# The first attention's threshold: ranks and comparisons moved to GpSimd as subtractions, ties counted one head earlier, one scatter per group

## Chip, cores and metric

The kernel runs on one core of a Trainium2 chip. The metric is the device time of one launch in microseconds (us). Engines: PE is TensorE, DVE is VectorE, ACT is ScalarE, POOL is GpSimd, SP is SyncE, which here only issues transfers.

## What is computed

Two transformer layers on x of 8 x 256 x 128, 16 heads of 8. Layer 0 has a sparse attention, then a mixture of 16 experts; layer 1 has an attention with rotary positions, then an MLP. The change touches the attention of layer 0 only:

```python
U = 27                                              # int(5 * log(256))
scores = jnp.einsum('bhqd,bhkd->bhqk', Q, K) / math.sqrt(D)
thresh = jax.lax.top_k(scores, U)[0][..., -1:]      # the 27th largest of 256, ties counted
scores = jnp.where(scores < thresh, -jnp.inf, scores)
attn = jax.nn.softmax(scores, axis=-1)
```

For each query row of each head the 27th largest of 256 scores is wanted, and smaller scores are dropped ahead of the softmax.

## The kernel before, in words

**Stages.** Projections of layer 0 (to about 40 us), the first attention (about 40 to 565 us), routing and experts (to about 690 us), projections and attention of layer 1, the MLP.

**The first attention.** It runs over 32 groups ("it" = 2h + p; p is the half of each double buffer), each four heads of one batch element; a head (j = 0 to 3) has 256 x 256 scores, as 2 tiles of 128 queries (qt). One pass over the four heads is called a step. Each engine has its own order, written out by hand, in which the stages of several groups are interleaved; engines meet at semaphores.

For a head: TensorE makes the scores (scores0, L959), ScalarE copies them to s_sb (save_scores, L673), VectorE takes the 8 largest with MAX8 (list_first, L1263). ScalarE takes the sign of score against the eighth largest, with its sum in side (signs, L661). TensorE rebuilds the scores in a PSUM bank with the listed ones pushed far down (rebuild, L971), VectorE lists the next 8 (list_second, L1274), and signs and rebuild are done again into the second bank. list_third (L1281) takes 8 more from it, leave_third (L1287) writes the bank without them to rest by MATCH_REPLACE (a MATCH_VALUE_LOAD is ahead of each), and list_last (L1293) takes the last 8 from rest. The first list_last of a head increments third_read, on which TensorE's next second rebuild waits, as it writes the same bank (L975). In VectorE's step (L1370 to L1429) at head j stand list_first of the head before, list_second of two heads before and the third and last lists of three heads before.

**The threshold** is found once per group k = it - 1, in VectorE's step at j = 3, where all four lists are there. A set with ties is taken out of the rebuilt scores together, so the kernel counts how many scores each list stands for. count_ties (L1301), sum_ties (L1308), rank_lists (L1313), rank_second (L1320), find_short (L1325, two comparisons with the constants in need), leave_short (L1333: candidates short of their rank get -2^100) and choose (L1339: the largest left is the threshold), one at a time between the instructions of the lists, each waiting for the one before by thr_step.

**GpSimd** (serve0, L495) does per step: the masks of group it - 2 (masks, L422: 8 TENSOR_SCALAR with is_lt against thr; the first waits for thr_done, each head also for the turned scores of the group before); split_peaks of group it - 1 (L446, four small operations in a row); stage_v (L434, waits for TensorE's product with the values of group it - 3). Ahead of some steps stands rstd (L402), behind some route_slots (L466, nine small operations) and scatter (L486, four indirect transfers of rows to the experts' buffer), for each of three chunks at steps 18, 26 and 34; in the first steps also add_bias and leave (L416).

**TensorE** (L1058) at head j: scores0; turned_scores of group it - 2 (L1001), which waits for the masks; first rebuild of the head before; second rebuild of two heads before; at j = 1 the product with the values; at j = 3 turn_peaks (L1023). **ScalarE** (L681) at head j: one exponential, signs(0), signs(1), save_scores; at j = 3 save_pkT (L653), which waits for turn_peaks. save_scores also waits until the masks of two groups before have read the buffer (L678).

At three steps (OUT_AT, L268: 12, 20, 28) VectorE adds the projected attention of a chunk and takes row statistics behind j = 3 (add_attention, L1492); three steps on it does the routing picks (L1453).

Of the kernel before, what the change touches and what calls it, by code (L numbers as in the profile page):

```python
# [12 lines left out]
P = 128  # L13
# [39 lines left out]
def build(nc, x, w0, bqk0, bv0, bo0, gate, w1, w2, w5, bqk1, bv1, bo1, ffw1, ffb1, ffw2, ffb2,  # L53
          ident_d, cos_d, sin_d, triu_d, rev_d, spill_d, sel_d, out):

    with ExitStack() as ctx:
# [62 lines left out]
        cand = sb("cand", [P, UT, CANDS])  # L119
        need = sb("need", [P, CANDS])  # L120
        thr = sb("thr", [P, 2, UT])
# [57 lines left out]
        third_read, last_done = sem("third_read"), sem("last_done")  # L179
        thr_step, thr_done = sem("thr_step"), sem("thr_done")  # L180
        masked = sem("masked")
# [216 lines left out]
        def _(pool):  # L398
# [23 lines left out]
            def masks(h, p, j):  # L422
# [9 lines left out]
                ins.then_inc(masked, 1)  # L432

            def stage_v(L, it):  # L434

                b, g = it // GROUPS, it % GROUPS
                if it is not first:
                    pool.wait_ge(pv_done[L], it)
                nc.gpsimd.tensor_copy(  # L439
                    v_st[:, :, :, 0:HV],  # L440
                    v_all[:, bass.ds(b * KT, KT), bass.ds(g, 1), :].rearrange("p t a (j d) -> p t (a j) d", d=HV),
                ).then_inc(v_staged[L], 1)
# [42 lines left out]

            def scatter(c):  # L486

                if c == 0:
                    pool.wait_ge(zeroed, 16)
                pool.wait_ge(slots_ready, c + 1)  # L490
                for t in range(c * CH, (c + 1) * CH):
                    pool.indirect_dma_start(dispatched[:, :], bass.IndirectOffsetOnAxis(slot_idx[:, t:t + 1], 0),
                                            xn_all[:, t, :], None).then_inc(scattered, 16)

            def serve0():  # L495

                def step(h, p):
                    s, k = back(h, p, 2), back(h, p, 1)
                    if live(s[0]):
                        for j in range(JH):  # L500
                            masks(*s, j)
                    if live(k[0]):
                        split_peaks(0, *k)
                    if live(s[0]):
                        stage_v(0, 2 * s[0] + s[1])

                for it in range(ITERS + 3):
                    if it - 1 in OUT_AT:
                        rstd(1, OUT_AT[it - 1])
                    step(it // 2, it % 2)  # L510
                    if it - 6 in OUT_AT:
                        route_slots(OUT_AT[it - 6])
                        scatter(OUT_AT[it - 6])
                    if it < CHUNKS:
                        add_bias(0, it, bo_b[0])
                    if it in PARTS_AT and PARTS_AT[it][1] < PARTS - 1:
                        leave(0, *PARTS_AT[it])
# [41 lines left out]
            route_slots(CHUNKS - 1)  # L559
            scatter(CHUNKS - 1)  # L560
            for r in range(RING):
# [663 lines left out]
        def _(dve):  # L1225
# [75 lines left out]
            def count_ties(h, p):  # L1301

                it = 2 * h + p
                dve.wait_ge(last_done, JH * it + JH)
                nc.vector.tensor_tensor(same[:], lists(p)[:, :, 0:2, :], lists(p)[:, :, 0:2, 7:8].to_broadcast([P, UT, 2, 8]), ALU.is_equal)\
                    .then_inc(thr_step, 1)

            def sum_ties(h, p):  # L1308

                dve.wait_ge(thr_step, 6 * (2 * h + p) + 1)  # L1310
                nc.vector.tensor_reduce(ties[:], same[:], AX_X, ALU.add).then_inc(thr_step, 1)

            def rank_lists(h, p):  # L1313

                it = 2 * h + p
                dve.wait_ge(thr_step, 6 * it + 2)
                nc.vector.scalar_tensor_tensor(out=rank[:].rearrange("p u r -> p (u r)"), in0=ties[:].rearrange("p u r -> p (u r)"), scalar=float(SEQ - 8),
                                               in1=side[:, p].rearrange("p u r -> p (u r)"), op0=ALU.add, op1=ALU.subtract).then_inc(thr_step, 1)

            def rank_second(h, p):  # L1320

                dve.wait_ge(thr_step, 6 * (2 * h + p) + 3)
                nc.vector.tensor_tensor(rank[:, :, 1], rank[:, :, 1], rank[:, :, 0], ALU.subtract).then_inc(thr_step, 1)

            def find_short(h, p):  # L1325

                dve.wait_ge(thr_step, 6 * (2 * h + p) + 4)
                nc.vector.tensor_tensor(short[:, :, 0:8], rank[:, :, 0:1].to_broadcast([P, UT, 8]),
                                        need[:, 0:8].unsqueeze(1).to_broadcast([P, UT, 8]), ALU.is_lt)
                nc.vector.tensor_tensor(short[:, :, 8:CANDS], rank[:, :, 1:2].to_broadcast([P, UT, CANDS - 8]),  # L1330
                                        need[:, 0:CANDS - 8].unsqueeze(1).to_broadcast([P, UT, CANDS - 8]), ALU.is_lt).then_inc(thr_step, 1)

            def leave_short(h, p):  # L1333

                dve.wait_ge(thr_step, 6 * (2 * h + p) + 5)
                nc.vector.scalar_tensor_tensor(out=cand[:], in0=short[:], scalar=-OUT_OF_REACH, in1=top[:, p, :, 7:KEEP],
                                               op0=ALU.mult, op1=ALU.add).then_inc(thr_step, 1)

            def choose(h, p):  # L1339

                it = 2 * h + p
                if since(h, p, 2):
                    dve.wait_ge(masked, JH * (it - 1))
                dve.wait_ge(thr_step, 6 * it + 6)
                nc.vector.tensor_reduce(thr[:, p], cand[:], AX_X, ALU.max).then_inc(thr_done, 1)  # L1345
# [24 lines left out]
            def attention0():  # L1370
                def lists0(h, p, j):
# [11 lines left out]
                    if count:  # L1383
                        count_ties(*k)
                    if j == 2 and live(t[0]):
                        reciprocals(0, 2 * t[0] + t[1])
                    if live(second_list[0]):
                        list_second(*second_list)
                    if picked is not None:
                        route_pick(picked, 2 * j + 1)  # L1390
                    if count:
                        sum_ties(*k)
                    if j == 2 and live(t[0]):
                        contexts(0, 2 * t[0] + t[1])
                    if leave:
                        list_third(*last_lists)
                    if count:
                        rank_lists(*k)
                    if leave:
                        leave_third(*last_lists, 0)  # L1400
                    if count:
                        rank_second(*k)
                    if leave:
                        leave_third(*last_lists, 1)
                    if count:
                        find_short(*k)
                    if leave:
                        list_last(*last_lists, 0)
                    if count:
                        leave_short(*k)  # L1410
                    if leave:
                        list_last(*last_lists, 1)
                    if count:
                        choose(*k)

# [95 lines left out]
            for i in range(CANDS):  # L1511
                nc.vector.memset(need[:, i:i + 1], float(TOPU - i))
            normalize(0, 1)
# [151 lines left out]
```

## Time and profile before

| | us |
|---|---|
| median of 3 runs | 927.92 (925.8 to 929.47) |
| the profiled execution, its own time | 935.35 |
| its span, first to last instruction | 933.5 |
| VectorE busy in the span | 706.4 (76%) |
| TensorE | 698.3 (75%) |
| ScalarE | 576.7 (62%) |
| GpSimd | 432.6 (46%) |

A timeline row reads: start in us, duration in us, engine, line of the kernel, operation, out<-in with shapes, count ("x2": two in a row, merged), and in brackets how long the engine had been idle ahead of it and who released it. Instructions of an engine overlap a little: the next one starts before the duration of the one before is over.

### The profile page before, as it was taken

Reading aid. Unit: us, or ns where it says so; the run is one execution under the profiler, and the core shown is the slowest. Engines: PE = TensorE matmul, PEld = TensorE weight load, DVE = VectorE, ACT = ScalarE, POOL = GpSimd, SP = SyncE. Lnnn points to the kernel's source line nnn. Section 1 sums busy time; section 2 is a strip of 40 time slices with the busy share of each in tenths; the row PEclk is TensorE's granted clock in tenths of the full one; section 3 lists DMA queues with packets and bytes.
Section 4 is the critical chain, followed back from the end, with each engine's and each line's share of the span. In section 5 each row is a group of like instructions: output and inputs, shape, how many; then the busy total and the mean of one; then the engine's idle time right before and its main releaser. Section 6 shows DMA issues by size and latency. Waiting matters only on the chain.

```text
span 933.5 us, 17798 instructions
## 1 busy us (share of the span) xinstructions
PE 698.3 (75%) x4889; PEld 404.7 (43%) x4936; DVE 706.4 (76%) x2398; ACT 576.7 (62%) x1693; POOL 432.6 (46%) x739
## 2 busy tenths in 40 slices
PE   6567778787677776877787765297365999998877
PEld 3233434344344444444344433297133544454545
DVE  6599999999999999999999993145475555555452
ACT  5577878888687887777877872022143656565521
POOL 3255646474564764636565366240755423241130
PEclk9798988989899998899988998599597999999989
DMA  2233010010000100100010101162102222221001
GB/s 77 74 122 101 22 41 17 18 39 14 27 30 19 38 26 26 31 17 24 21 50 24 41 29 58 39 201 66 45 29 75 75 74 74 73 86 58 1 12 34
DMA packets 46952, 44.96 MB, mean 48 GB/s; under 512 B 4748, under 2 KB 34444, under 8 KB 46872
## 3 DMA queue, kind: packets, MB, share of 16 engines
q1 hardware_dynamic: 44568, 37.74, 13.0%
q0 software_dynamic: 2304, 6.29, 2.3%
q8 instruction: 33, 0.54, 0.2%
q14 instruction: 47, 0.39, 0.1%
HBM read 33.01 MB, written 11.01 MB: 47 GB/s over the span
## 4 chain that ended last, share of the span: by engine, by line
DVE 39%; PE 21%; DMA 11%; ACT 8%; issue 8%; POOL 6%; SPq 6%; POOLq 0%; DVEq 0%; ACTq 0%
DVE rest L1290 8%; DVE top L1285 6%; DMA ring<-parts_d 6%; DVE top L1271 6%; DVE top L1278 6%; DVE top L1296 5%; ACT sign L669 5%; SPq L330 4%; DMA parts_d<-hT 2%; PE ps L1045 2%; PE ps L978 2%; PE ps L1169 2%; SPq L318 2%; PE ps L926 2%; POOL xn_all L572 2%
## 5 line engine op out<-in xcount | busy, mean ns | idle before, releaser
L431 POOL TENSOR_SCALAR drop<-s_sb,thr 128x256 bf16<-128x256 f32 x256 | 230.6, 920 | 164.6 <-DVE thr L1345 164.5
L669 ACT ACTIVATE sign<-s_sb,top 128x256 bf16<-128x256 f32 x512 | 253.3, 496 | 44.8 <-DVE top L1271 43.3
L978 PE MATMUL ps<-sign,far_b 128*128 128x512 bf16 x209 | 86.2, 412 | 87.3 <-DVE top L1296 69.3
L1353 DVE TENSOR_REDUCE row_max<-ps 128x4 f32<-128x1024 f32 x64 | 78.3, 1224 | 57.6 <-PE ps L998 55.8
L979 PE MATMUL ps<-ones_b,low_b 128*128 128x512 bf16 x256 | 104.1, 407 | 17.6 <-ACT sign L669 15.5
L1010 PE MATMUL ps<-pkT,sel 128*128 128x512 bf16 x256 | 102.2, 399 | 19.3 <-ACT pt_sb L650 11.3
L1271 DVE MAX8 top<-s_sb 128x8 f32<-128x256 f32 x256 | 95.5, 417 | 19.5 <-ACT s_sb L679 19.1
L1290 DVE MATCH_REPLACE8 rest<-top,ps 128x256 f32<-128x256 f32 x256 | 105.6, 420 | 0.0
L983 PE MATMUL ps<-ring 128*128 128x256 bf16 x512 | 104.9, 289 | 0.0
L1013 PE MATMUL ps<-ring 128*128 128x256 bf16 (+1 forms) x512 | 104.0, 286 | 0.0
L1296 DVE MAX8 top<-rest 128x8 f32<-128x256 f32 x256 | 99.3, 421 | 0.0
L1285 DVE MAX8 top<-ps 128x8 f32<-128x256 f32 x256 | 96.8, 422 | 3.1 <-PE ps L983 3.0
L1278 DVE MAX8 top<-ps 128x8 f32<-128x256 f32 x256 | 95.6, 417 | 1.9 <-PE ps L983 1.9
L669 ACT ACTIVATION_READ_ACCUMULATOR sign<-s_sb,top 128x1 f32 x512 | 95.6, 187 | 0.0
L978 PEld LDWEIGHTS ps<-sign,far_b 128*128 128x128 bf16 x256 | 26.1, 102 | 135.3 <-ACT sign L669 67.5
L983 PEld LDWEIGHTS ps<-ring 128*128 128x128 bf16 x512 | 52.8, 103 | 69.6 <-issue 15.9
L679 ACT ACTIVATE s_sb<-ps 128x512 f32<-128x512 f32 x128 | 73.7, 576 | 6.7 <-PE ps L968 5.3
L659 ACT ACTIVATE pkT<-ps 12x256 bf16<-12x256 f32 x64 | 23.7, 370 | 86.8 <-PE ps L1032 86.7
L650 ACT ACTIVATE pt_sb<-ps 128x512 f32<-128x512 f32 x128 | 71.9, 587 | 4.7 <-PE ps L1013 4.4
L439 POOL COPY v_st<-v_all 128x72 f32<-128x72 f32 (+1 forms) x64 | 16.1, 251 | 126.6 <-PE ps L1045 126.6
L650 ACT ACTIVATE e_sb<-ps 128x512 f32<-128x512 f32 x128 | 71.7, 586 | 4.9 <-PE ps L1019 3.4
L1013 PEld LDWEIGHTS ps<-ring 128*128 128x128 bf16 (+1 forms) x512 | 51.4, 100 | 37.7 <-issue 9.4
(160 smaller groups left out, 1276.4 us busy)
## 6 DMA issues: line engine op xcount, KB each, us to landing
ring<-parts_d SPq DMA_DIRECT2D x192, 48.0 KB
ring<-parts_d SPq DMA_DIRECT2D x64, 144.0 KB
parts_d<-hT SPq DMA_DIRECT2D x96, 64.0 KB, 2.5
ring<-in_w SPq DMA_DIRECT2D x16, 256.0 KB, 3.0
ring<-in_w POOLq DMA_DIRECT2D x16, 256.0 KB, 3.9
dispatched<-zero_rows SPq DMA_DIRECT2D x1, 1280.0 KB, 8.3
xg<-dispatched SPq DMA_DIRECT2D x4, 320.0 KB, 5.1
expert_out<-y_sb SPq DMA_DIRECT2D x16, 80.0 KB, 2.4
```

The costliest lines, as they stand in the source:

```text
L431: ins = nc.gpsimd.tensor_scalar(drop[:, j, qt, :], s_sb[:, p, u, :], thr[:, p, u:u + 1], None, ALU.is_lt)
L650: nc.scalar.activation(pt1[p][:, j].rearrange("p a n -> p (a n)"), ps[:, 4 + j % 2, :], ACT.Exp, scale=SCALE)\
L669: ins = nc.scalar.activation(sign[:, r, j % 2, qt, :], s_sb[:, p, u, :], ACT.Sign, scale=-1.0, bias=top[:, p, u, 8 * r + 7:8 * r + 8], acc ...
L978: nc.tensor.matmul(out, far_b[:], sign[:, r, j % 2].rearrange("p q n -> p (q n)"), start=True, stop=False, skip_group_check=True)
L979: nc.tensor.matmul(out.rearrange("p (a n) -> p a n", n=P), low_b[:], ones_b[:].unsqueeze(1).to_broadcast([P, JH, P]), start=False, stop=Fa ...
L983: mm = nc.tensor.matmul(out[:, qt * SEQ:(qt + 1) * SEQ], q[:, qt * P:(qt + 1) * P], k, start=False, stop=(qt == KT - 1), skip_group_check= ...
L1013: mm = nc.tensor.matmul(out[:, kt * SEQ:(kt + 1) * SEQ], k[:, kt * P:(kt + 1) * P], q, start=False, stop=(L == 1 and kt == KT - 1), skip_g ...
L1271: ins = nc.vector.max(top[:, p, u, 0:8], s_sb[:, p, u, :])
L1278: ins = nc.vector.max(top[:, p, KT * j + qt, 8:16], ps_rebuilt[0][:, qt * SEQ:(qt + 1) * SEQ])
L1285: nc.vector.max(top[:, p, KT * j + qt, 16:24], ps_rebuilt[1][:, qt * SEQ:(qt + 1) * SEQ]).then_inc(last_step[j], 1)
L1290: nc.vector.match_replace(rest[:, qt, :], top[:, p, KT * j + qt, 16:24], ps_rebuilt[1][:, qt * SEQ:(qt + 1) * SEQ], NEG)\
L1296: nc.vector.max(top[:, p, KT * j + qt, 24:32], rest[:, qt, :]).then_inc(last_done if qt else third_read, 1)
```

## The change

On VectorE: rank_lists, rank_second and find_short go. count_ties and sum_ties move from j = 3 to j = 2 of the same step, behind list_third and behind the first leave_third, and wait for the second lists only. leave_short stands in j = 3 behind list_first, waits for GpSimd's short_done and becomes a plain addition; choose stands behind list_second. On GpSimd, at the end of each step: rank_lists and find_short as five operations: ranks of 16 elements, second rank of 8, two subtractions of 64 and 136 elements, and over all 200 a tensor_scalar (is_lt 0, times -2^100). need has a second row, as SEQ - 8 is now taken into the constants. scatter issues one of its four transfers per step, in four steps.

```diff
-        need = sb("need", [P, CANDS])
+        need = sb("need", [P, 2, CANDS])
...
+            def rank_lists(h, p):
+
+                it = 2 * h + p
+                pool.wait_ge(ties_done, it + 1)
+                pool.wait_ge(signs_done[1], JH * it + JH)
+                nc.gpsimd.tensor_tensor(rank[:], ties[:], side[:, p], ALU.subtract).then_inc(rank_step, 1)
+                pool.wait_ge(rank_step, 4 * it + 1)
+                nc.gpsimd.tensor_tensor(rank[:, :, 1], rank[:, :, 1], rank[:, :, 0], ALU.subtract).then_inc(rank_step, 1)
+
+            def find_short(h, p):
+
+                it = 2 * h + p
+                if since(h, p, 1):
+                    pool.wait_ge(cand_done, it)
+                nc.gpsimd.tensor_tensor(short[:, :, 0:8], rank[:, :, 0:1].to_broadcast([P, UT, 8]),
+                                        need[:, 0, 0:8].unsqueeze(1).to_broadcast([P, UT, 8]), ALU.subtract).then_inc(rank_step, 1)
+                pool.wait_ge(rank_step, 4 * it + 2)
+                nc.gpsimd.tensor_tensor(short[:, :, 8:CANDS], rank[:, :, 1:2].to_broadcast([P, UT, CANDS - 8]),
+                                        need[:, 1, 0:CANDS - 8].unsqueeze(1).to_broadcast([P, UT, CANDS - 8]), ALU.subtract).then_inc(rank_step, 1)
+                pool.wait_ge(rank_step, 4 * it + 4)
+                nc.gpsimd.tensor_scalar(short[:], short[:], 0.0, -OUT_OF_REACH, ALU.is_lt, ALU.mult).then_inc(short_done, 1)
...
-            def scatter(c):
-
-                if c == 0:
+            def scatter(c, n):
+
+                if c == 0 and n == 0:
                     pool.wait_ge(zeroed, 16)
                 pool.wait_ge(slots_ready, c + 1)
-                for t in range(c * CH, (c + 1) * CH):
-                    pool.indirect_dma_start(dispatched[:, :], bass.IndirectOffsetOnAxis(slot_idx[:, t:t + 1], 0),
-                                            xn_all[:, t, :], None).then_inc(scattered, 16)
+                t = c * CH + n
+                pool.indirect_dma_start(dispatched[:, :], bass.IndirectOffsetOnAxis(slot_idx[:, t:t + 1], 0),
+                                        xn_all[:, t, :], None).then_inc(scattered, 16)
...
+                    if live(k[0]):
+                        rank_lists(*k)
+                        find_short(*k)
+
+                for it in range(ITERS + 6):
                     if it - 1 in OUT_AT:
                         rstd(1, OUT_AT[it - 1])
                     step(it // 2, it % 2)
                     if it - 6 in OUT_AT:
                         route_slots(OUT_AT[it - 6])
-                        scatter(OUT_AT[it - 6])
+                    for n in range(CH):
+                        if it - 6 - n in OUT_AT:
+                            scatter(OUT_AT[it - 6 - n], n)
...
             def count_ties(h, p):
 
                 it = 2 * h + p
+                dve.wait_ge(second_done, JH * it + JH)
+                nc.vector.tensor_tensor(same[:], lists(p)[:, :, 0:2, :], lists(p)[:, :, 0:2, 7:8].to_broadcast([P, UT, 2, 8]), ALU.is_equal)\
+                    .then_inc(same_done, 1)
+
+            def sum_ties(h, p):
+
+                dve.wait_ge(same_done, 2 * h + p + 1)
+                nc.vector.tensor_reduce(ties[:], same[:], AX_X, ALU.add).then_inc(ties_done, 1)
+
+            def leave_short(h, p):
+
+                it = 2 * h + p
                 dve.wait_ge(last_done, JH * it + JH)
-                nc.vector.tensor_tensor(same[:], lists(p)[:, :, 0:2, :], lists(p)[:, :, 0:2, 7:8].to_broadcast([P, UT, 2, 8]), ALU.is_equal)\
-                    .then_inc(thr_step, 1)
-
-            def sum_ties(h, p):
-
-                dve.wait_ge(thr_step, 6 * (2 * h + p) + 1)
-                nc.vector.tensor_reduce(ties[:], same[:], AX_X, ALU.add).then_inc(thr_step, 1)
-
-            def rank_lists(h, p):
-
-                it = 2 * h + p
-                dve.wait_ge(thr_step, 6 * it + 2)
-                nc.vector.scalar_tensor_tensor(out=rank[:].rearrange("p u r -> p (u r)"), in0=ties[:].rearrange("p u r -> p (u r)"), scalar=float(SEQ - 8),
-                                               in1=side[:, p].rearrange("p u r -> p (u r)"), op0=ALU.add, op1=ALU.subtract).then_inc(thr_step, 1)
-
-            def rank_second(h, p):
-
-                dve.wait_ge(thr_step, 6 * (2 * h + p) + 3)
-                nc.vector.tensor_tensor(rank[:, :, 1], rank[:, :, 1], rank[:, :, 0], ALU.subtract).then_inc(thr_step, 1)
-
-            def find_short(h, p):
-
-                dve.wait_ge(thr_step, 6 * (2 * h + p) + 4)
-                nc.vector.tensor_tensor(short[:, :, 0:8], rank[:, :, 0:1].to_broadcast([P, UT, 8]),
-                                        need[:, 0:8].unsqueeze(1).to_broadcast([P, UT, 8]), ALU.is_lt)
-                nc.vector.tensor_tensor(short[:, :, 8:CANDS], rank[:, :, 1:2].to_broadcast([P, UT, CANDS - 8]),
-                                        need[:, 0:CANDS - 8].unsqueeze(1).to_broadcast([P, UT, CANDS - 8]), ALU.is_lt).then_inc(thr_step, 1)
-
-            def leave_short(h, p):
-
-                dve.wait_ge(thr_step, 6 * (2 * h + p) + 5)
-                nc.vector.scalar_tensor_tensor(out=cand[:], in0=short[:], scalar=-OUT_OF_REACH, in1=top[:, p, :, 7:KEEP],
-                                               op0=ALU.mult, op1=ALU.add).then_inc(thr_step, 1)
+                dve.wait_ge(short_done, it + 1)
+                nc.vector.tensor_tensor(cand[:], short[:], top[:, p, :, 7:KEEP], ALU.add).then_inc(cand_done, 1)
 
             def choose(h, p):
 
                 it = 2 * h + p
                 if since(h, p, 2):
                     dve.wait_ge(masked, JH * (it - 1))
-                dve.wait_ge(thr_step, 6 * it + 6)
+                dve.wait_ge(cand_done, it + 1)
                 nc.vector.tensor_reduce(thr[:, p], cand[:], AX_X, ALU.max).then_inc(thr_done, 1)
...
                         route_place(placed, j)
                     if count:
-                        count_ties(*k)
+                        leave_short(*k)
                     if j == 2 and live(t[0]):
                         reciprocals(0, 2 * t[0] + t[1])
                     if live(second_list[0]):
                         list_second(*second_list)
+                    if count:
+                        choose(*k)
                     if picked is not None:
                         route_pick(picked, 2 * j + 1)
-                    if count:
-                        sum_ties(*k)
                     if j == 2 and live(t[0]):
                         contexts(0, 2 * t[0] + t[1])
                     if leave:
                         list_third(*last_lists)
-                    if count:
-                        rank_lists(*k)
+                    if j == 2 and live(k[0]):
+                        count_ties(*k)
                     if leave:
                         leave_third(*last_lists, 0)
-                    if count:
-                        rank_second(*k)
+                    if j == 2 and live(k[0]):
+                        sum_ties(*k)
                     if leave:
                         leave_third(*last_lists, 1)
-                    if count:
-                        find_short(*k)
-                    if leave:
                         list_last(*last_lists, 0)
-                    if count:
-                        leave_short(*k)
-                    if leave:
                         list_last(*last_lists, 1)
-                    if count:
-                        choose(*k)
...
             for i in range(CANDS):
-                nc.vector.memset(need[:, i:i + 1], float(TOPU - i))
+                nc.vector.memset(need[:, 1, i:i + 1], float(TOPU - i))
+                if i < 8:
+                    nc.vector.memset(need[:, 0, i:i + 1], float(TOPU - i - (SEQ - 8)))
```

## Rows read from the trace of the kernel before

**Rows 1.** Busy time by stretch: us, PE, PEld, DVE, ACT, POOL (counts), PEclk, DMA share, GB/s
```profile
100.00:560.00 460.00, 346.14 (x2477) 189.85 (x2518) 444.44 (x1684) 362.38 (x1189) 254.12 (x398) 0.93 0.09 28
```
**Rows 2.** Waits of VectorE, 58 to 565 us: us in total, times, longest
```profile
DVE top L1271 <- ACT s_sb L679: 10.8, 26, 1.0
```
**Rows 3.** Timeline of VectorE: end of j = 2, then j = 3 of one step
```profile
446.83 0.08 DVE L1290 MATCH_VALUE_LOAD rest<-top,ps 128x8 f32 x1
...
449.41 0.28 DVE L1311 TENSOR_REDUCE ties<-same 128x16 f32<-128x128 f32 x1
449.59 0.76 DVE L1285 MAX8 top<-ps 128x8 f32<-128x256 f32 x2
450.26 0.17 DVE L1317 SCALAR_TENSOR_TENSOR rank<-ties,side 128x16 f32<-128x16 f32 x1
450.34 0.09 DVE L1290 MATCH_VALUE_LOAD rest<-top,ps 128x8 f32 x1
...
450.74 0.17 DVE L1323 TENSOR_TENSOR rank<-rank 128x8 f32<-128x8 f32 x1
450.81 0.10 DVE L1290 MATCH_VALUE_LOAD rest<-top,ps 128x8 f32 x1
...
451.21 0.23 DVE L1328 TENSOR_TENSOR short<-rank,need 128x64 f32<-128x64 f32 x1
451.35 0.30 DVE L1330 TENSOR_TENSOR short<-rank,need 128x136 f32<-128x136 f32 x1
451.55 0.43 DVE L1296 MAX8 top<-rest 128x8 f32<-128x256 f32 x1
451.89 0.36 DVE L1336 SCALAR_TENSOR_TENSOR cand<-short,top 128x200 f32<-128x200 f32 x1
452.16 0.43 DVE L1296 MAX8 top<-rest 128x8 f32<-128x256 f32 x1
452.50 0.35 DVE L1345 TENSOR_REDUCE thr<-cand 128x8 f32<-128x200 f32 x1
452.75 0.76 DVE L1271 MAX8 top<-s_sb 128x8 f32<-128x256 f32 x2
```
**Rows 4.** Timeline of all engines, the same step and the next
```profile
452.13 0.38 PE L978 MATMUL ps<-sign,far_b 128*128 128x512 bf16 x1 [1.50 <-DVE top L1296]
...
453.19 0.37 ACT L659 ACTIVATE pkT<-ps 12x256 bf16<-12x256 f32 x1 [1.96 <-PE ps L1032]
...
455.91 0.57 ACT L679 ACTIVATE s_sb<-ps 128x512 f32<-128x512 f32 x1
...
456.58 0.75 DVE L1271 MAX8 top<-s_sb 128x8 f32<-128x256 f32 x2 [0.30 <-ACT s_sb L679]
```
**Rows 5.** Groups of GpSimd by shape: busy us, mean ns of one, idle before, releaser
```profile
L431 POOL TENSOR_SCALAR drop<-s_sb,thr 128x256 bf16<-128x256 f32 x256 | 230.6, 920 | 164.6 <-DVE thr L1345 164.5
...
L414 POOL TENSOR_TENSOR x_sb<-x_sb,bo_sb 128x512 f32<-128x512 f32 x8 | 10.1, 1266 | 1.2 <-DVE v_all L1251 1.2
```
**Rows 6.** Timeline of GpSimd: small operations, the staging of values, the masks
```profile
329.41 0.20 POOL L476 TENSOR_TENSOR rs<-rs,spill 128x4 f32<-128x4 f32 x1
329.69 0.20 POOL L478 TENSOR_TENSOR rs<-rs 128x4 f32<-128x4 f32 x1
329.85 0.20 POOL L479 TENSOR_TENSOR rs<-rs 128x4 f32<-128x4 f32 x1
...
446.08 0.25 POOL L439 COPY v_st<-v_all 128x72 f32<-128x72 f32 x1 [0.81 <-PE ps L1045]
...
452.95 6.31 POOL L431 TENSOR_SCALAR drop<-s_sb,thr 128x256 bf16<-128x256 f32 x7 [6.62 <-DVE thr L1345]
```
**Rows 7.** Timeline behind a set of scatters: its last transfer, and VectorE in the next step
```profile
335.63 0.95 POOL L492 DMA_INDIRECT dispatched<-xn_all,slot_idx  x1 [0.30 <-issue]
...
341.65 0.76 DVE L1285 MAX8 top<-ps 128x8 f32<-128x256 f32 x2 [0.52 <-PE ps L983]
```
**Rows 8.** Timeline of GpSimd in a step with an addition: masks behind the root
```profile
238.23 5.41 POOL L431 TENSOR_SCALAR drop<-s_sb,thr 128x256 bf16<-128x256 f32 x6
```

More of the change, by code:

```diff
@@ L179, in build @@
         third_read, last_done = sem("third_read"), sem("last_done")
-        thr_step, thr_done = sem("thr_step"), sem("thr_done")
+        same_done, ties_done, rank_step, short_done = sem("same_done"), sem("ties_done"), sem("rank_step"), sem("short_done")
+        cand_done, thr_done = sem("cand_done"), sem("thr_done")
         masked = sem("masked")
@@ L505, in step @@
                         stage_v(0, 2 * s[0] + s[1])
-                for it in range(ITERS + 3):
+                    if live(k[0]):
+                        rank_lists(*k)
+                        find_short(*k)
+                for it in range(ITERS + 6):
                     if it - 1 in OUT_AT:
@@ L559, in _ @@
             route_slots(CHUNKS - 1)
-            scatter(CHUNKS - 1)
+            for n in range(CH):
+                scatter(CHUNKS - 1, n)
             for r in range(RING):
```

## The prediction

> **What bounds the kernel now.** I read first the stretches of the span. In the first attention VectorE is busy 97% of the time, TensorE 75%, ScalarE 79%, GpSimd 55% [rows 1]. The change touches only this attention, a pipeline over 32 groups of four heads (a step each; four heads, j = 0 to 3). So it looks as if every VectorE instruction taken away shortened the span. The second view, the waits of VectorE, says otherwise: 26 times in 32 steps it waits in list_first for ScalarE's copy of the scores, up to 1.0 us, 10.8 us together [rows 2]; with smaller waits for TensorE about 16 us in all. The timeline shows where in a step that wait lies and what it hangs on.
>
> Third, VectorE's own order in the last head (j = 3) of a step [rows 3]. Instructions overlap, so I count an instruction from its start to the next one's start. Sum of ties 0.18; ranks 0.08; second rank 0.07; the two comparisons 0.14 and 0.20; the candidates 0.27; the choice of the threshold 0.25. Two MAX8 take 0.67, a match-replace with its load 0.40.
>
> Fourth, the chain across engines behind the same head [rows 4]. list_last starts at 451.55 [rows 3]. Its end frees the bank: TensorE starts the second rebuild at 452.13, then turns the peaks; ScalarE, idle for 1.96 us, copies them at 453.19, does one exponential, four signs, and the scores at 455.91; VectorE can start list_first at 456.58, after waiting 0.30. From 451.55 to 456.58 are **5.03 us, set by this chain**; VectorE's own work in them is 4.73, of which 0.27 (candidates) and 0.25 (choice) belong to the threshold. This is the section to watch: what leaves it on VectorE does not shorten it.
>
> **The change, part by part.**
> *Removed from VectorE.* Ranks, second rank, both comparisons: 0.08 + 0.07 + 0.14 + 0.20 = 0.49 us per step. The candidates become an addition of the same 200 elements; I leave them at 0.27 (the row of 136 elements with two inputs takes 0.20, of 200 elements 0.27 [rows 3], so the length decides). If VectorE alone set the pace, that would be 32 x 0.49 = 15.7 us saved.
>
> *Moved on VectorE.* The count and the sum of ties go from j = 3 to j = 2 of the same step. Candidates go to right behind list_first of j = 3 and the choice behind list_second, that is ahead of list_last. In the chain's section that takes 0.52 out of 4.73 us of VectorE work, and the section stays 5.03: its wait grows from 0.30 to about 0.82. The other section (from list_first of j = 1 to the first list_last of j = 3) loses 0.49 and gains 0.52: **+0.03**. So of the 0.49 nothing is left in an ordinary step.
>
> *Added on GpSimd, and the new wait.* GpSimd now does in a row: a subtraction of 16 elements, one of 8, one of 64, one of 136, and a comparison with a multiplication on 200. VectorE waits for its end (short_done) at the candidates, and in order behind that wait stand list_second, the choice, list_third and the rest of the head, for which TensorE, ScalarE and the masks wait. Let S be the start of the sum of ties, between the two match-replaces of j = 2.
> VectorE reaches the candidates at S + 0.18 (sum) + 0.40 (second match-replace) + 0.67 (list_last twice) + 0.67 (list_first twice) = S + 1.92.
> GpSimd: the sum takes 0.28 [rows 3]; a mask starts 0.10 after the end of the threshold (452.50 + 0.35 to 452.95) [rows 3, 6], so it starts at S + 0.38. Small operations take 0.20, and one that waits for the one before starts 0.28 after it, one that doesn't 0.16 [rows 6]. A two-input operation of 512 elements takes 1.27 [rows 5], from 0.20 at 8 elements: 2.1 ns an element, so 64 take 0.32 and 136 take 0.47 (estimates). Starts: ranks S + 0.38, second rank + 0.66, first comparison + 0.82, second + 1.10 (in order, it overlaps the end of the one before by 0.04), its end + 1.57, the last operation + 1.65, as it waits.
> The last operation has no row. Nearest is the mask, the same kind of instruction with the same comparison: 920 ns for 256 elements [rows 5], 2.9 ns an element above 0.20, so 0.76 for 200. From below: a copy of 72 elements takes 0.25 us [rows 6], about 0.8 ns an element above 0.20, so 0.36. From above: if the multiplication costs as much again as the comparison, 0.20 + 2 x 0.56 = 1.32. I take 0.76, by the nearest row. The end is S + 2.41, VectorE goes on 0.08 later: S + 2.49. **The stall is 0.57 us per step**; by the bounds 0.17 and 1.13; and if the whole chain on GpSimd were 0.6 shorter, none.
> The Trainium skill (GPSIMD Engine Reference, Engine selection) says that on GpSimd an operation with one input runs at roughly line rate, and only two-input ones about 2x slower than on VectorE. By that rule the stall would lie near the lower bound. The mask's 2.9 ns an element does not agree with it for a comparison; what it would make of the time is rival B.
> Is GpSimd free at S? Its masks start 1.40 us after list_last and take 7.2 us; then the peaks and the staging of values follow, which ends at 446.08 + 0.25 = 446.33 [rows 6]. The second match-replace of j = 2 starts at 446.83 [rows 3]; with the count of ties moved ahead of it, S would lie at about 447.0, 0.7 us later. So yes, by 0.7 us.
>
> *Earlier masks.* The threshold is now chosen 1.7 us ahead of list_last instead of 0.95 behind it. TensorE gets the drops about 2.7 us earlier in the step. But the chain above does not go through the masks in an ordinary step: the signs wait for none of them, and the scores' copy at 455.91 waits for the first two, which end at about 454.8 (452.95 + 2 x 0.92) already. Worth nothing there. In the three steps with an addition of the projected attention, GpSimd takes the root for the norm first and the masks start late (238.23) [rows 8]; there the masks gate the copy, everything is counted from the addition behind the choice, and so the 0.49 is really saved: -0.49 + 0.57 = +0.08 each.
>
> *Scatters, one per group.* Now four indirect transfers in a row (0.95 + 0.30, about 1.3 us each) keep GpSimd until 336.58, some 1.4 us after the threshold could have started the masks, and VectorE then waits, 0.52 in one place, for TensorE [rows 7]. It happens in two steps inside the attention. With one scatter per step this goes, though slot numbers and the first scatter now stand behind the ranks and ahead of the masks (nine operations of 0.28 or less, then a transfer of 1.3 with its gap, some 4 us, against 1.5 us that candidates, list_second and choice take): the masks then start about 1.5 us after list_last, as in an ordinary step now, and no longer 2.8. About -0.7 each, -1.4. The third set lies behind the attention, as before. The later scatters (1.3 us) fit into the 1.5 us.
>
> *Setup.* Eight more memsets of one column, 0.1 us, beside VectorE's waits for the input. Nothing.
>
> *Sum.* 23 ordinary steps x (0.03 + 0.57) = +13.8; three with an addition, +0.2; three in which routing picks fill the chain's section on VectorE (some 0.15 saved in each), +1.4; the three first and last steps, whose pipeline is not full, +0.5; scatters -1.4. Together **+14.5 us**. The profiled execution took 935.35 us (span 933.5); it would take 950. The median of the runs, 927.92, is 7.4 lower; the same sum on it gives **942 us**.
>
> **The rivals.**
> *B: GpSimd is in time, or nearly.* With the last operation at the copy's pace (0.36) the stall is 0.17: 23 x 0.20 + 3 x (-0.32) + 0.4 - 1.4 = +3, 931 us; with no stall at all 0.7 - 1.5 - 0.4 - 1.4 = -3, 925 us. For it: the new instruction has immediate scalars, where the mask reads its threshold from memory and writes bf16. Against it: the mask's row. The Trainium skill's sentence on one-input operations (GPSIMD Engine Reference, Engine selection) speaks for it. Chance 0.28. A measurement here can tell some 0.5% (4.6 us) from no change, so this counts as the same.
> *C: faster.* VectorE sets the pace and the chain of 5.03 us gives way: if the peaks' copy and the signs were not bound to list_last of j = 3, for instance because the rebuild starts earlier, the 0.49 would be saved in each step. 32 x 0.49 = 15.7, plus scatters 1.4: 911 us without a stall; with a stall of 0.17, 916. It decides where the stall is under 0.35 and the wait in list_first does not grow. For it: VectorE's 97%. Against it: the wait of 0.30 in 26 of 32 steps. Chance 0.14.
> *D: much slower.* Comparison and multiplication cost twice the mask: a stall of 1.13, 23 x 1.16 + 3 x 0.64 + 3 x 1.0 - 1 = +31, 959 us. Chance 0.10.
> *E: the change does nothing on the chip,* as the routing or a later stage takes up the difference: the stages behind the attention start with its end and work off a fixed chain, so they only shift. Counted in B.
>
> **How the numbers follow.** Forecast 0.48; its own range, with the last operation between 0.55 and 0.95, is 936 to 948. B 0.28, C 0.14, D 0.10. The range over the cases from B to the near half of D is 924 to 954. Faster by over 0.5%: C with a bit of B, 0.15. Slower: the forecast, D and a little of B, 0.58. Same: 0.27.
>
> **What would show it.** In the changed profile: VectorE idle before the candidates' addition, released by GpSimd's last operation, about 0.6 us 32 times (18 us); the five operations of GpSimd 2.0 us from first start to last end, the last 0.76; VectorE's wait in list_first of j = 1 grown from 0.30 to 0.8; list_last of j = 3 to that list_first still 5.0 us; masks starting ahead of list_last; the ordinary step about 0.6 us longer than now. Wrong if the last operation takes under 0.4 us, if VectorE does not wait at the candidates, or if the section of 5.03 us shrinks.

## The result and the profile after

The changed kernel takes 963.9 us (median of 4 runs, 956.4 to 969.5) against 927.3 before: ratio 1.0375 (95% interval 1.0331 to 1.0419), **36.6 us slower**. The prediction said 942, range 924 to 954: the sign was right, the size missed by more than half. The profiled execution of the changed kernel took 959.64 us (span 957.8) against 935.35.

VectorE's waits in the first attention, changed kernel (columns as in [rows 2]):

```profile
DVE top L1300 <- ACT s_sb L708: 24.5, 27, 1.5
DVE cand L1347 <- POOL short L455: 18.6, 31, 1.2
DVE rs L1469 <- ACT logits L656: 2.6, 3, 0.9
DVE top L1307 <- PE ps L1012: 2.6, 3, 1.7
DVE top L1314 <- PE ps L1012: 2.1, 5, 0.5
```

Both waits that the prediction named are there: the candidates wait for GpSimd in every step, and the wait in list_first that was 10.8 us [rows 2] is 24.5. GpSimd's groups by shape, columns as in [rows 5]:

```profile
L432 POOL TENSOR_SCALAR drop<-s_sb,thr 128x256 bf16<-128x256 f32 x256 | 231.3, 922 | 28.7 <-DVE thr L1355 28.3
L455 POOL TENSOR_SCALAR short<-short 128x200 f32<-128x200 f32 x32 | 28.4, 889 | 3.0
...
L452 POOL TENSOR_TENSOR short<-rank,need 128x136 f32<-128x136 f32 x32 | 13.5, 422 | 0.0
...
L449 POOL TENSOR_TENSOR short<-rank,need 128x64 f32<-128x64 f32 x32 | 9.6, 300 | 0.0
```

An ordinary step of the changed kernel, timeline of all engines, from the sum of ties (its start is the prediction's S, 454.90) to list_first of j = 1:

```profile
454.90 0.27 DVE L1340 TENSOR_REDUCE ties<-same 128x16 f32<-128x128 f32 x1
...
455.25 0.22 POOL L440 TENSOR_TENSOR rank<-ties,side 128x16 f32<-128x16 f32 x1 [1.06 <-DVE ties L1340]
...
456.15 0.73 DVE L1300 MAX8 top<-s_sb 128x8 f32<-128x256 f32 x2
...
456.48 0.89 POOL L455 TENSOR_SCALAR short<-short 128x200 f32<-128x200 f32 x1
...
457.47 0.37 DVE L1347 TENSOR_TENSOR cand<-short,top 128x200 f32<-128x200 f32 x1 [0.59 <-POOL short L455]
...
458.43 0.34 DVE L1355 TENSOR_REDUCE thr<-cand 128x8 f32<-128x200 f32 x1
...
458.87 7.22 POOL L432 TENSOR_SCALAR drop<-s_sb,thr 128x256 bf16<-128x256 f32 x8 [1.50 <-DVE thr L1355]
...
460.15 0.74 DVE L1325 MAX8 top<-rest 128x8 f32<-128x256 f32 x2
...
461.77 0.37 ACT L688 ACTIVATE pkT<-ps 12x256 bf16<-12x256 f32 x1 [1.65 <-PE ps L1061]
...
465.16 0.75 DVE L1300 MAX8 top<-s_sb 128x8 f32<-128x256 f32 x2 [0.71 <-ACT s_sb L708]
```

GpSimd's chain runs from 455.25 to 457.37, VectorE goes on at S + 2.57 (predicted S + 2.49), the masks start ahead of list_last (460.15), and from list_last to list_first of j = 1 are 5.01 us, as in [rows 3, 4]. So the ordinary step changes in the way that was forecast, and by a little more: 16.48 us instead of 15.75, +0.73 where the prediction had +0.60. What the prediction did not have is in an earlier step of the same kernel:

```profile
210.17 0.89 POOL L455 TENSOR_SCALAR short<-short 128x200 f32<-128x200 f32 x1
...
211.13 1.15 POOL L421 TENSOR_TENSOR rope_t<-qk_all,hT 128x512 f32<-128x512 f32 x1
211.16 1.35 DVE L1347 TENSOR_TENSOR cand<-short,top 128x200 f32<-128x200 f32 x1 [0.59 <-POOL short L455]
```

The same addition of 200 elements takes 1.35 us instead of 0.37 while a subtraction of 512 elements (leave) runs on GpSimd. VectorE's idle time does not show it, as the instruction counts as busy: the waits of VectorE are the same in these steps as in others, only the step is 17.46 us long instead of 16.48. It is so in 13 of 32 steps, ten times 1.35 us (leave) and three times 1.46 (add_bias).

### The profile page after: what moved, and what is told of

The parts are those of the page before. It is cut to its first block, busy times and chain, and to the rows that moved or that the text cites. A ratio compares the mean times of both kernels' runs of the same rounds, so it can differ in the third digit from the quotient of the medians.

```text
span 957.8 us, 17902 instructions
## 1 busy us (share of the span) xinstructions
PE 703.2 (73%) x4889; PEld 408.6 (43%) x4936; DVE 705.4 (74%) x2278; ACT 579.3 (60%) x1693; POOL 498.5 (52%) x899
## 4 chain that ended last, share of the span: by engine, by line
DVE 34%; PE 23%; POOL 18%; ACT 9%; issue 7%; DMA 6%; SPq 3%; POOLq 0%; DVEq 0%; ACTq 0%
DVE top L1314 6%; DVE rest L1319 6%; POOL drop L432 6%; DVE top L1307 5%; ACT sign L698 5%; DVE top L1300 4%; DMA ring<-parts_d 3%; POOL short L455 3%; DVE top L1325 3%; PE ps L1074 2%; DVE cand L1347 2%; PE ps L1027 2%; PE ps L1198 2%; PE ps L1039 2%; PE ps L1207 2%
## 5 line engine op out<-in xcount | busy, mean ns | idle before, releaser
L1325 DVE MAX8 top<-rest 128x8 f32<-128x256 f32 x256 | 94.8, 411 | 0.0
```

The source lines that it names most:

```text
L1325: nc.vector.max(top[:, p, KT * j + qt, 24:32], rest[:, qt, :]).then_inc(last_done if qt else third_read, 1)
```

## The experiments

All edits are to the changed kernel unless the kernel before is named. Ratios are to the kernel before on the same chip (the changed kernel: 1.0375).

**1. The large operations wait for the candidates.**

```diff
+                    if 1 <= it and (it < CHUNKS or it in PARTS_AT and PARTS_AT[it][1] < PARTS - 1):
+                        pool.wait_ge(cand_done, it)
                     if it < CHUNKS:
                         add_bias(0, it, bo_b[0])
```

> The changed kernel, but GpSimd's large subtractions and additions of 512 elements (leave, add_bias) wait for the candidates (cand_done) instead of starting right behind short_done. Theory (VectorE's addition of candidates, with two SBUF inputs, is held while GpSimd's 1.2 us two-input operation runs, about 1.0 us in 14 steps): the addition takes 0.37 us in all 32 steps and the kernel is some 14 us faster than the changed one, about 950 us. Rival (the addition is long for a reason of its own in these early steps, and GpSimd's work only happens to be there): it stays 1.35 us in those steps, about 964 us.

Measured: 954.0 us, ratio 1.0274 (1.0209 to 1.0338). All 32 additions are short:

```profile
L1349 DVE TENSOR_TENSOR cand<-short,top x32: 367/369/387, 55.6 to 585.9; 128x200 f32<-128x200 f32 x32
```

(line, count, then minimum, median, maximum in ns; it was 367/369/1465.) The steps that were 17.46 us are 16.47. The hold is real and goes with GpSimd's instruction. The gain of 10 us is 4 short of the 14 expected. In this execution ten steps show a wait of 1.4 to 1.5 us in list_first where the changed kernel has six of 1.2 to 1.5 (see the clock, below); four more steps at 0.65 us are 2.6 of the 4.

**2. No last operation on GpSimd.** The comparison and the multiplication become part of VectorE's instruction, so the comparison is done as min(top, 2^100 x short), with 0.5 taken off the constants.

```diff
-                nc.gpsimd.tensor_scalar(short[:], short[:], 0.0, -OUT_OF_REACH, ALU.is_lt, ALU.mult).then_inc(short_done, 1)
...
-                nc.vector.tensor_tensor(cand[:], short[:], top[:, p, :, 7:KEEP], ALU.add).then_inc(cand_done, 1)
+                nc.vector.scalar_tensor_tensor(out=cand[:], in0=short[:], scalar=OUT_OF_REACH, in1=top[:, p, :, 7:KEEP],
+                                               op0=ALU.mult, op1=ALU.min).then_inc(cand_done, 1)
```

> The changed kernel without GpSimd's last operation (200 elements, 0.89 us): VectorE takes min(top, 2^100 * short) in one instruction, with the constants shifted by one half. Theory (the stall at the candidates comes from the length of GpSimd's chain): GpSimd is done before VectorE arrives, the stall of 0.59 us is gone, VectorE's instruction now may start while GpSimd's adds run and is held or not by when they start; about 0.66 x 31 = 20 us faster than the changed one, 944 us. Rival of the prediction (VectorE alone sets the pace): the step falls by the stall and by the removed 0.49 us, 930 us or less.

Measured: 934.4 us, ratio 1.0045 (0.9999 to 1.0092), 30 us under the changed kernel. The stall is gone, and an ordinary step is 15.79 or 15.80 us, that is 0.68 less. The hold is shorter, since GpSimd's large subtraction starts earlier and VectorE meets only its end, about 0.43 us less in 13 steps, 5.6 us:

```profile
119.93 1.16 POOL L421 TENSOR_TENSOR rope_t<-rope_t,hT 128x512 f32<-128x512 f32 x1
120.39 0.93 DVE L1345 SCALAR_TENSOR_TENSOR cand<-short,top 128x200 f32<-128x200 f32 x1
```

VectorE's instruction again ends 0.23 us after GpSimd's. Stall and hold together are some 27 of the 30 us; in the rest, list_first waits 1.2 to 1.5 us in three steps instead of six. The rival (VectorE sets the pace, 930 or less) falls: the step did not drop below 15.75.

**3. Both edits.**

> Both edits. Theory: neither a stall nor a hold; the step is that of the kernel before, as the section from list_last of j = 3 to list_first of j = 1 stays 5.0 us with VectorE waiting 0.8 us in it; the last group's late ranks (some 4 us) stay: 928 to 934 us. Rival C of the prediction (VectorE sets the pace): 0.49 us a step saved, 911 to 916 us.

Measured: 922.8 us, ratio 0.9935 (0.9909 to 0.9962). The ordinary step is 15.79: the step of before plus 0.04, with 0.49 us less work on VectorE in it, and VectorE waits 0.84 in list_first of j = 1. So the section of 5.03 us takes up what VectorE saves. The kernel is still 6.5 us faster than before, and 5 us below the theory's range of 928 to 934: its three steps with an addition are 18.65 to 19.6 us instead of 20.0, the steps behind the scatters are 15.85 and 15.79 us instead of 17.26 and 16.55, and in no ordinary step does list_first wait longer than 0.85 us, where five of the kernel before wait 0.64 to 1.02 us instead of 0.30.

**4. The kernel before, peaks turned ahead of the second rebuild.** In TensorE's order at j = 3:

```diff
+                        if j == 3 and live(k[0]):
+                            turn_peaks(0, *k)
                         if live(second_list[0]):
                             rebuild(1, *second_list)
...
-                        if j == 3 and live(k[0]):
-                            turn_peaks(0, *k)
```

> The kernel before with one edit: at j = 3 TensorE turns the peaks ahead of the second rebuild instead of behind it. Theory (the section of 5.03 us is set by list_last, second rebuild, turned peaks, the peaks' copy, an exponential, four signs, the scores' copy): the copy of the peaks no longer waits for list_last, VectorE's wait of 0.30 us and more in list_first of j = 1 goes, 10 us of waits in sum, so about 919 us. Rival (that wait comes from another chain, for instance ScalarE's own load): no change, 927 us.

Measured: 920.3 us, ratio 0.9904 (0.9872 to 0.9936). VectorE's wait in list_first falls from 10.8 us in 26 places to this:

```profile
DVE top L1271 <- ACT s_sb L679: 1.7, 4, 0.8
```

and the ordinary step from 15.75 to 15.38. The copy of the peaks now stands at 438.22, ahead of list_last at 438.66. This shows which chain sets the section: list_last, second rebuild, peaks, their copy, then the signs.

**5. Both edits and the peaks first** (the edits of 1, 2 and 4 together).

> The kernel with both edits of before (adds wait for the candidates, no last operation on GpSimd) and with the peaks turned ahead of the second rebuild. Theory: with the section's chain loosened VectorE alone sets the pace, and its 0.49 us a step less now counts: the step falls from 15.79 to about 14.95 us and the kernel to about 903 us (15 to 20 us under the one with both edits alone). Rival: another chain of ScalarE and TensorE of about the same length is next, and the step stays above 15.4 us, 912 us or more.

Measured: **899.2 us**, ratio 0.9677 (0.9622 to 0.9732). The ordinary step is 14.86 us; VectorE has no wait left in it. Against experiment 4 (15.38) the step is 0.52 shorter: with the chain out of the way the change's 0.49 us count in full.

**6. The candidates and the choice back behind list_last.** The one thing undone is the place of two instructions on VectorE:

```diff
-                    if count:
-                        leave_short(*k)
...
-                    if count:
-                        choose(*k)
...
                         list_last(*last_lists, 0)
+                    if count:
+                        leave_short(*k)
+                    if leave:
                         list_last(*last_lists, 1)
+                    if count:
+                        choose(*k)
```

> The changed kernel with one thing undone: the candidates and the choice stand again behind the two list_last of j = 3, in the section that the chain of 5.03 us sets; ranks and comparisons stay on GpSimd. Theory: GpSimd has 2.7 us more, so no stall; nothing of GpSimd runs beside the candidates' addition, so no hold; the candidates and the choice hide again in the 5.03 us, VectorE's wait in list_first of j = 1 is 0.30 again, and the 0.49 us taken off VectorE is saved in the other section: ordinary step 15.26 us, kernel 912 us. Rival (the moves to GpSimd cost by themselves, for instance through slower instructions of VectorE beside GpSimd's): 927 us or more.

Measured: **910.2 us**, ratio 0.9814 (0.9755 to 0.9874), 54 us under the changed kernel. VectorE around list_last, no wait ahead of the candidates:

```profile
447.05 0.41 DVE L1325 MAX8 top<-rest 128x8 f32<-128x256 f32 x1
447.39 0.35 DVE L1347 TENSOR_TENSOR cand<-short,top 128x200 f32<-128x200 f32 x1
447.65 0.42 DVE L1325 MAX8 top<-rest 128x8 f32<-128x256 f32 x1
447.99 0.34 DVE L1355 TENSOR_REDUCE thr<-cand 128x8 f32<-128x200 f32 x1
...
452.06 0.75 DVE L1300 MAX8 top<-s_sb 128x8 f32<-128x256 f32 x2 [0.29 <-ACT s_sb L708]
```

From 447.05 to 452.06 are 5.01 us again, the wait is 0.29 again, and the ordinary step is 15.25. GpSimd's five operations are all there, with the long last one. So in the ordinary step the moves to GpSimd cost nothing by themselves; where VectorE asks for their result decides. The theory expected no hold at all, but the first two steps still have one, as GpSimd's subtraction runs there behind an addition and so later (starts 54.02 and 69.29; the candidates take 0.82 and 0.80 us).

**7. More work on GpSimd beside the candidates,** one operation of 512 elements in each of seven late steps.

> The changed kernel with one more operation of 512 elements on GpSimd right behind its last comparison in seven late steps, into a tile that nobody reads: three kinds, with two SBUF inputs (steps 22, 30), one input and an immediate scalar (23, 31), a copy (24, 32), a memset (25). Theory (only what reads two SBUF inputs on both engines at once is held): VectorE's addition takes some 1.4 us beside the two-input kind and 0.37 beside the others. Rival (any GpSimd operation holds it): long beside all four. Second rival (the port is not the cause, only the early steps are slow): 0.37 in all.

A single run, 966.5 us. Pairs of GpSimd's operation and VectorE's addition, in order of time (two inputs; one input and a scalar; a copy; a memset), merged from the timelines of the two engines:

```profile
428.08 1.04 POOL L552 TENSOR_TENSOR idle_out<-bo_sb 128x512 f32<-128x512 f32 x1
428.11 1.24 DVE L1364 TENSOR_TENSOR cand<-short,top 128x200 f32<-128x200 f32 x1 [0.59 <-POOL short L457]
446.82 1.51 POOL L554 TENSOR_SCALAR idle_out<-bo_sb 128x512 f32<-128x512 f32 x1
446.84 0.81 DVE L1364 TENSOR_TENSOR cand<-short,top 128x200 f32<-128x200 f32 x1 [0.49 <-POOL short L457]
463.79 0.61 POOL L556 COPY idle_out<-bo_sb 128x512 f32<-128x512 f32 x1
463.83 0.79 DVE L1364 TENSOR_TENSOR cand<-short,top 128x200 f32<-128x200 f32 x1 [0.59 <-POOL short L457]
480.81 0.53 POOL L558 MEMSET idle_out<- 128x512 f32 x1
480.86 0.37 DVE L1364 TENSOR_TENSOR cand<-short,top 128x200 f32<-128x200 f32 x1 [0.59 <-POOL short L457]
```

The theory was half right. Beside the memset, which reads nothing, VectorE's addition is not held; beside the two-input operation and the copy it is held until about 0.2 us past the other's end; beside the operation with a scalar it is lengthened by 0.44 only. The second round (steps 30 to 32) gives the same three values, 1.24, 0.81 and 0.79. So a single input on GpSimd is enough. Why the operation with a scalar lets VectorE in before its own end is open.

**8. The four scatters together again.**

```diff
-                    for n in range(CH):
-                        if it - 6 - n in OUT_AT:
-                            scatter(OUT_AT[it - 6 - n], n)
+                    if it - 6 in OUT_AT:
+                        for n in range(CH):
+                            scatter(OUT_AT[it - 6], n)
```

> The changed kernel with the four scatters of a chunk together again. Theory: in the steps behind 18 and 26 the slot numbers and four transfers keep GpSimd some 7.5 us behind short_done, the masks start 5 to 6 us late, TensorE's rebuild waits, VectorE loses some 3 us in each of these two steps: 6 us slower than the changed kernel, 970 us. Rival (the early threshold gives the masks slack enough): no difference, 964 us.

Measured: 973.7 us, ratio 1.0489 (1.0432 to 1.0546). The two steps concerned are 20.84 and 19.84 us instead of 16.60 and 16.48, with waits of up to 3.8 us in list_first; that is 7.6 of the 10 us, where the theory had 6 in all. GpSimd's order shows why, the masks start 8 us after the last operation of the ranks ended:

```profile
354.13 0.89 POOL L455 TENSOR_SCALAR short<-short 128x200 f32<-128x200 f32 x1
...
358.05 1.24 POOL L515 DMA_INDIRECT dispatched<-xn_all,slot_idx  x1 [0.90 <-POOL slot_idx L507]
...
363.12 5.44 POOL L432 TENSOR_SCALAR drop<-s_sb,thr 128x256 bf16<-128x256 f32 x6
```

**9. The edits of 6 and of 4.**

> The changed kernel with candidates and choice behind list_last as in the kernel before, and the peaks turned ahead of the second rebuild. Theory: VectorE has no wait left in an ordinary step, its work is 15.38 (the step of the kernel before with the peaks first) less 0.49, 14.9 us: 900 us, like the kernel with the short GpSimd chain and the peaks first. Rival (a later choice, so later masks, costs once VectorE is faster): above 905 us.

Measured: 900.5 us, ratio 0.9674 (0.963 to 0.9718), ordinary step 14.87: the same as experiment 5. Two roads lead there; this one needs no new arithmetic.

**10. The kernel before with the scatters alone.**

> The kernel before with the change of the scatters alone, one per step. Theory (the prediction's term of 0.7 us in two steps): the waits behind the third and fourth transfer go, 1.5 us faster, 925.8 us, which is within the noise; in the trace VectorE's waits for TensorE behind steps 18 and 26 are gone. Rival: more than 4 us faster.

Measured: 927.7 us, ratio 0.9968 (0.9931 to 1.0005), so no difference that can be told from noise. Both steps lose their excess: 15.75 us behind step 18 (17.26 before) and 15.87 behind step 26 (16.55). That is 2.2 us, where the sum had 1.4.

## Why the prediction missed

*The section of 5.03 us takes up what leaves it: shown.* 5.01 us in the changed kernel, 5.01 in experiment 6, and it gives way when its chain is loosened (experiments 4, 5, 9). Of the 0.49 us nothing was left, as forecast; experiment 3 measured the rearrangement without the stall as +0.04 us a step against +0.03.

*The stall: right mechanism, a little short.* Predicted 0.57. Idle was 0.59, and in VectorE's starts 0.66, since its last MAX8 no longer overlaps a successor (456.15 + 0.66 = 456.81 to 457.47). In GpSimd's chain the two wide subtractions were shorter (0.30 and 0.42 instead of 0.32 and 0.47), the last operation longer: 0.89 instead of 0.76. The mask's pace was the nearer row, and still too fast; the copy's was not near. Over 31 steps 20 us instead of 18. Experiments 2 and 3 take the stall away by a shorter chain on GpSimd, experiment 6 by asking for its result later.

*GpSimd's large operations beside the candidates: the term that was missing.* The step that failed is the one under "Is GpSimd free at S?", together with the sum, which has no term for it: the prediction asked whether GpSimd was free ahead of the ranks, and never what it starts behind them. In the kernel before, leave and add_bias stood behind the staging of values, where no VectorE instruction with two SBUF inputs ran. What ran beside them kept its usual time, as here in the kernel before (0.42 us is also the median of this match-replace):

```profile
115.51 1.16 POOL L420 TENSOR_TENSOR rope_t<-rope_t,hT 128x512 f32<-128x512 f32 x1
115.73 0.42 DVE L1290 MATCH_REPLACE8 rest<-top,ps 128x256 f32<-128x256 f32 x1
```

The change put the ranks ahead of them, so that they start at the very moment short_done lets the candidates go. 10 x 0.98 + 3 x 1.09 = 13 us, which the sum had at nothing. Experiment 1 shows the hold by removing it, experiment 7 by adding it where it wasn't. The Trainium skill (GPSIMD Engine Reference, Key points) says that GpSimd shares its SBUF interfaces with VectorE, with contention for VectorE instructions in a 2-port mode or with two SBUF inputs; the trace agrees (1.35 us against 0.37). With the measured 13 us of the hold in it, the sum would have been 14.5 + 13 = 27.5.

*One input on GpSimd.* The Trainium skill's sentence that on GpSimd an operation with one input runs at roughly line rate (GPSIMD Engine Reference, Engine selection) fits the copy of experiment 7 (512 elements in 0.61 us) and not the comparison (200 in 0.89) or the multiplication with a scalar (512 in 1.51); for these the measurement decides.

*The last group.* Booked with half a microsecond. From list_last of the last full step to the last threshold are 14.4 us (581.33 to 595.69), before 12.5. The ranks are not the reason: the candidates do wait 1.24, but from the last list_last to the last threshold are 2.45 us (593.24 to 595.69), before 2.77. In the profiled execution of the changed kernel VectorE's list_second waits 1.71 us for TensorE at the start of this step (587.21), where before it did not wait, and TensorE's matmuls took 0.63 us there instead of 0.38. How much of the 1.9 belongs to the change is open.

*The scatters* saved more than the 1.4 us (experiment 10: 2.2), and with the ranks on GpSimd they had become necessary (experiment 8). *The three steps with an addition* were 19.3 to 21.2 us; the held addition lengthened the first of them.

*The sum against the measurement.* Between the profiled executions the last mask starts 30.9 us later (571.5 and 602.4), though the first list starts 2.1 us earlier (34.5 and 32.4), so the attention is 33.0 us longer. Stall 20 + hold 13 + last group 2 + what is left of the ordinary step 2 (0.07 in 23 steps) - scatters 2 - additions and routing 2 make 33. (The last term: the three steps with an addition are 60.85 us instead of 60.15, the three with routing picks 51.88 instead of 49.51; six stalls and one hold in them are 4.9 us.) Against the sum's 14.5 the hold is 13 us and the ordinary step's +0.73 instead of +0.60 another 3. Of what is left to the 36.6 of the medians I can show only the direction: the profiled execution of before was 8 us longer than its median, and what lies behind the attention is 6.6 us longer in it than in the one after (362.0 against 355.4).

*The slow clock.* In six steps of the changed kernel list_first waits 1.2 to 1.5 us instead of 0.84. They are steps in which TensorE was granted less, 0.81 to 0.91 on average. One such step and one at the full clock, busy time by stretch (columns as in [rows 1]; the first has a held addition in it too, 0.98 of its 2.05 us more):

```profile
143.06:161.59 18.53, 13.96 (x87) 7.20 (x88) 16.23 (x56) 13.30 (x43) 11.36 (x19) 0.82 0.05 18
230.57:247.05 16.48, 12.78 (x98) 7.66 (x100) 15.05 (x56) 13.67 (x44) 10.20 (x18) 1.00 0.05 19
```

At the lower of its two levels (1.2 GHz) a matmul of the rebuild takes 0.63 us instead of 0.38, and the rebuild lies in the chain of 5 us: 0.65 us more there. In experiment 1 it happened in ten steps, in experiments 3, 5 and 6 in none. The stalls at the candidates do not account for it: of the 31 stretches from one threshold to the next, 18 were granted less than full speed in the changed kernel, and 17 in the kernel before, which has no such stall. What brings the lower level about stays open. It may be part of what spreads the changed kernel's runs over 956 to 970 us, as their mean granted clocks run from 0.918 (956.4 us) down to 0.894 (968.3) and 0.901 (969.5).

## What to carry to other kernels

Work taken off the busiest engine counts only outside the sections that a chain through other engines sets: find such sections by the waits that remain, and let what must be computed hide in them instead of moving it out. When a helper engine gets a step in the middle of its order, ask what it starts right behind that step and what it then shares with the engine that it has just released. A result from a helper should be asked for as late as the consumer's order allows: the same five operations cost 20 us of stall when their result was asked for in one place, and nothing when it was asked for 2.4 us later.

## What was not expected of the hardware

A VectorE instruction with two SBUF inputs is held by a GpSimd instruction that merely reads SBUF: 0.79 us instead of 0.37 beside a copy of 0.61, 0.81 beside an operation with a scalar of 1.51, 1.24 beside a two-input one of 1.04, and 0.37 beside a memset. VectorE's instructions with at most one SBUF input (MAX8, match-replace) kept their 0.41 to 0.43 us beside GpSimd's two-input operations in the kernel before. It goes the other way too: in experiment 6 a GpSimd cast that started 0.03 us after the candidates took 0.36 us instead of 0.19. A comparison with a multiplication on GpSimd costs 0.89 us for 200 elements, as much as the mask's comparison of 256 (0.92). The time of a held instruction is counted as busy, so no table of waits shows it; the maximum beside the median of one line does.
